# Causal masks of attention as a triangle product on VectorE, and the last slot's second-head cast on ScalarE

### Which function is being tuned?

```python
xn = layernorm(x)                                  # x: 16 x 2048 x 1024, float32
q, k, v = heads(xn @ Wq + bq), heads(xn @ Wk + bk), heads(xn @ Wv + bv)   # 16 heads of 64
att = where(tril, q @ k.T / 8, -inf)
o = softmax(att) @ v
s = layernorm(o @ Wo + bo) * gamma + beta
g = silu((silu(xn @ wg.T) * (xn @ wu.T)) @ wd.T)   # hidden 3072, int32 weights / 127
return x + s * g
```

### What was edited?

The mask matmuls are gone, and with them their two constant tiles. In a diagonal step VectorE multiplies the two 128x128 diagonal blocks of each head's exponentials in place by a 0/1 triangle, in one instruction per head, before the cast. In the 12 steps of the last slot that do not touch the diagonal, ScalarE casts the second head, right after the exponentials. The new semaphores `v_mask` and `a_cast` order this.

```diff
+DIAG = [n for n, (qb, i) in enumerate(STEPS) if i >= 2 * qb]
+def on_scalar(g):
+    return g // 20 == 7 and STEPS[g % 20][1] < 2 * STEPS[g % 20][0]
+def scalar_casts(b, g):
+    return sum(on_scalar(n) for n in range(NPOS)) * b + sum(on_scalar(n) for n in range(g))
...
+    tri3 = tri_s[:, :].rearrange("p (j n) -> p j n", j=2)
...
 # TensorE, scores
-                                            stop=m == 2 and not diag, tile_position=(h * 64, 0))
-                            if j == 1 and m == 2 and not diag:
+                                            stop=m == 2, tile_position=(h * 64, 0))
+                            if j == 1 and m == 2:
                                 ins.then_inc(t_sc, 1)
-                    if diag:
-                        for m in range(2):
-                            for h in range(2):
-                                at = h * 1024 + j * 512 + c0
-                                ins = pe.matmul(psc[:, at:at + 128], half_s[R[h], m * 128:(m + 1) * 128],
-                                                mask_s[R[h], m * 128:(m + 1) * 128], start=False, stop=m == 1,
-                                                tile_position=(h * 64, 0))
-                                if j == 1 and m == 1:
-                                    ins.then_inc(t_sc, 1)
...
 # ScalarE, after the two exponentials of a step
+                        if on_scalar(g):
+                            part = slice(512 - n0, 512 + n1)
+                            act.wait_ge(a_exp, G * 2 + 2)
+                            if G > 1:
+                                act.wait_ge(t_av, G - 1)
+                            act.activation(PH[G % 2][1][:, part], PF32[1][:, part], AF.Copy).then_inc(a_cast, 1)
...
 # VectorE
+                        diag = g % 20 in DIAG
                         for h in range(2):
-                            ve.wait_ge(a_exp, G * 2 + h + 1)
+                            if h == 0 or not on_scalar(g):
+                                ve.wait_ge(a_exp, G * 2 + h + 1)
+                            if diag:
+                                tri = PF32[h][:, 512 - n0:512 + n0].rearrange("p (j n) -> p j n", j=2)[:, :, 0:128]
+                                ve.tensor_mul(tri, tri, tri3).then_inc(v_mask, 1)
+                                ve.wait_ge(v_mask, (b * 64 + g // 20 * 8 + DIAG.index(g % 20)) * 2 + h + 1)
                             if G > 1 and h == 0:
                                 ve.wait_ge(t_av, G - 1)
-                            ve.tensor_copy(PH[G % 2][h][:, part], PF32[h][:, part]).then_inc(v_cast, 1)
+                            if h == 0 or not on_scalar(g):
+                                ve.tensor_copy(PH[G % 2][h][:, part], PF32[h][:, part]).then_inc(v_cast, 1)
                         for h in range(2):
-                            ve.wait_ge(v_cast, G * 2 + h + 1)
+                            if h == 1 and on_scalar(g):
+                                ve.wait_ge(a_cast, scalar_casts(b, g) + 1)
+                            else:
+                                ve.wait_ge(v_cast, G * 2 + h + 1 - scalar_casts(b, g))
                             ve.tensor_sub(PL[G % 2][h][:, part], PF32[h][:, part],
                                           PH[G % 2][h][:, part]).then_inc(v_ph, 1)
```

More of the change, by code:

```diff
@@ L156, in build_program @@
     idf_in = nc.dram_tensor("identf", [128, 128], F32, kind="ExternalInput")
-    half_in = nc.dram_tensor("halves", [128, 256], BF16, kind="ExternalInput")
-    mask_in = nc.dram_tensor("masks", [128, 256], BF16, kind="ExternalInput")
+    tri_in = nc.dram_tensor("tri", [128, 256], F32, kind="ExternalInput")
     blk_in = nc.dram_tensor("blocks", [128, 64], BF16, kind="ExternalInput")
@@ L175, in build_program @@
     idf_s = SB("idf_s", [128, 128], F32)
-    half_s = SB("half_s", [128, 256], BF16)
-    mask_s = SB("mask_s", [128, 256], BF16)
+    tri_s = SB("tri_s", [128, 256], F32)
     blk_s = SB("blk_s", [128, 64], BF16)
@@ L225, in build_program @@
     v_cast = SEM("v_cast")
+    a_cast = SEM("a_cast")
+    v_mask = SEM("v_mask")
     v_ph = SEM("v_ph")
@@ L350, in end @@
                 sp.wait_ge(fence, NENG * (f + 1))
-            for dst, src in ((idf_s, idf_in), (half_s, half_in), (mask_s, mask_in),
+            for dst, src in ((idf_s, idf_in), (tri_s, tri_in),
                              (blk_s, blk_in), (cneg_s, cneg_in), (bcols, bqkv_in)):
@@ L595, in scores @@
                     sc = 2 * i + j
-                    diag = sc * 128 >= qb * 512
                     q0 = qb * 512 + 512 - N
@@ L667, in turned @@
                     ins.then_inc(t_xt, 1)
-            pe.wait_ge(ld_const, 96)
+            pe.wait_ge(ld_const, 80)
             for b in range(B_PER_CORE):
@@ L818, in normalise @@
                         prep(b, (4, 6, 12, 14).index(tt))
-            act.wait_ge(ld_const, 96)
+            act.wait_ge(ld_const, 80)
             for b in range(B_PER_CORE):
@@ L1002, in _ @@
             ve.memset(eps_s[:, :], 1e-5).then_inc(v_eps, 1)
-            ve.wait_ge(ld_const, 96)
+            ve.wait_ge(ld_const, 80)
             for b in range(B_PER_CORE):
@@ L1162 @@
     x = f(L0_attn_x)
-    rows = np.arange(128)
-    cols = np.arange(128)
-    halves = np.zeros((128, 256), dtype=np.float32)
-    masks = np.zeros((128, 256), dtype=np.float32)
-    for m in range(2):
-        k = m * 64 + rows % 64
-        halves[:, m * 128:(m + 1) * 128] = k[:, None] == cols[None, :]
-        masks[:, m * 128:(m + 1) * 128] = np.where(cols[None, :] < k[:, None], -32768.0, 0.0)
+    tri = np.triu(np.ones((128, 128), dtype=np.float32))
     blocks = np.zeros((128, 64), dtype=np.float32)
@@ L1192 @@
         identf=np.eye(128, dtype=np.float32),
-        halves=halves.astype(ml_dtypes.bfloat16),
-        masks=masks.astype(ml_dtypes.bfloat16),
+        tri=np.ascontiguousarray(np.concatenate([tri, tri], axis=1)),
         blocks=blocks.astype(ml_dtypes.bfloat16),
```

### What does the profiler show before the change?

How to read it: one execution, slowest core, us unless ns; L and a number is a source line. 1 busy time by engine, 2 the same in 40 slices (tenths; PEclk the granted TensorE clock), 3 DMA queues, 4 the chain that set the end, 5 groups by cost and what they waited for, 6 DMA issues and landing times.

```text
span 4647.6 us, 90108 instructions; the slowest of 8 cores (4629.9 to 4647.6 us)
## 1 busy us (share of the span) xinstructions
PE 4428.4 (95%) x34752; PEld 2711.2 (58%) x34752; DVE 2009.7 (43%) x3105; ACT 1464.8 (32%) x2436; POOL 23.9 (1%) x52
## 2 busy tenths in 40 slices
PE   6999999996999999999999999999879999999998
PEld 4544444443776667766754444444346776667765
DVE  4466666666312222222346666666652222222222
ACT  5344444454211111111334444444541111111111
POOL 0000000000000000000000000000000000000000
PEclk9999999998999999999999999999999999999999
DMA  3222222112554454534521010100035453344542
GB/s 106 46 53 58 53 44 48 31 33 80 171 177 127 132 168 154 177 126 136 182 85 31 24 35 26 31 24 17 21 98 175 155 177 132 132 168 151 177 132 99
DMA packets 188883, 464.29 MB, mean 100 GB/s; under 512 B 22706, under 2 KB 55860, under 8 KB 187700
## 3 DMA queue, kind: packets, MB, share of 16 engines
q1 hardware_dynamic: 186932, 439.67, 29.0%
q0 software_dynamic: 1536, 18.88, 2.5%
HBM read 427.00 MB, written 52.43 MB: 103 GB/s over the span
## 4 chain that ended last, share of the span: by engine, by line
PE 84%; issue 5%; DVE 4%; ACT 4%; DMA 2%; SPq 1%; DVEq 0%; ACTq 0%
PE ps_sc L710 27%; PE ps_j L546 13%; PE ps_sc L724 7%; PE ps_j L743 7%; PE ps_j L557 7%; PE ps_o L638 7%; PE ps_sc L602 6%; PE ps_s L743 3%; PE ps_o L743 3%; PE ps_s L648 3%; DVE arena_r L1042 2%; ACT arena_r L856 2%; DMA arena_r<-scr_gu 1%; PE ps_sc L611 1%; DMA arena_r<-x 0%
## 5 line engine op out<-in xcount | busy, mean ns | idle before, releaser
L710 PE MATMUL ps_sc<-arena_x,arena_r 128*128 128x256 bf16 x12288 | 1356.1, 274 | 34.6 <-DVE arena_r L1094 17.3
L710 PEld LDWEIGHTS ps_sc<-arena_x,arena_r 128*128 128x128 bf16 x12288 | 1205.6, 98 | 185.6 <-issue 38.9
L856 ACT ACTIVATE arena_r<-ps_sc,negm_s 128x1024 f32<-128x1024 f32 (+2 forms) x640 | 598.6, 984 | 953.1 <-PE ps_sc L602 598.0
L1094 DVE SCALAR_TENSOR_TENSOR arena_r<-ps_sc,arena_r 128x256 f32<-128x256 f32 x384 | 162.8, 424 | 1465.1 <-PE ps_sc L710 935.0
L546 PE MATMUL ps_j<-arena_x,arena_r 128*128 128x512 bf16 x3072 | 697.6, 381 | 19.9 <-DVE arena_r L952 16.1
L1039 DVE CAST arena_r<-arena_r 128x1024 bf16<-128x1024 f32 (+2 forms) x640 | 391.0, 613 | 680.6 <-ACT arena_r L856 674.4
L1042 DVE TENSOR_TENSOR arena_r<-arena_r 128x1024 bf16<-128x1024 f32 (+2 forms) x640 | 650.3, 1057 | 0.1
L546 PEld LDWEIGHTS ps_j<-arena_x,arena_r 128*128 128x128 bf16 x3072 | 286.4, 98 | 389.5 <-issue 63.5
L638 PE MATMUL ps_o<-arena_r 128*64 128x512 bf16 (+3 forms) x3840 | 422.2, 356 | 49.7 <-DVE arena_r L1042 43.7
L901 ACT ACTIVATE arena_r<-ps_sc 128x256 f32<-128x256 f32 x384 | 147.2, 384 | 980.8 <-PE ps_sc L710 980.6
L602 PE MATMUL ps_sc<-arena_r 64*128 64x512 bf16 (+3 forms) x3840 | 425.5, 347 | 13.8 <-ACT arena_r L856 13.7
(11 more groups left out here) (69 smaller groups left out, 2360.5 us busy)
## 6 DMA issues: line engine op xcount, KB each, us to landing
arena_r<-scr_gu SPq DMA_DIRECT2D x384, 512.0 KB, 6.8
arena_r<-scr_wd SPq DMA_DIRECT2D x384, 256.0 KB, 2.7
arena_r<-x SPq DMA_DIRECT2D x64, 512.0 KB, 5.2
arena_r<-sums SPq DMA_DIRECT2D x256, 64.0 KB, 2.0
scr_o<-arena_r SPq DMA_DIRECT2D x128, 128.0 KB, 1.9
arena_r<-scr_o SPq DMA_DIRECT2D x32, 512.0 KB, 6.6
y<-arena_r SPq DMA_DIRECT2D x32, 512.0 KB, 2.9
scr_gu<-wgu POOLq DMA_DIRECT2D x24, 512.0 KB, 6.4
```

Source lines behind the costliest of these rows:

```text
L710: ins = pe.matmul(bank[:, 0:BT], GU[n % RING][:, at:at + 128], x_of(dc)[:, tok:tok + BT], start=i == 0, stop=i == 15)
L856: act.activation(PF32[h][:, 512 - n0:512 + n1], psc[:, h * 1024 + 512 - n0:h * 1024 + 512 + n1], AF.Exp, bias=negm_s[:, (u % 2) * 2 + h:(u ...
L1094: ve.scalar_tensor_tensor(HF[hc % 2][:, :], pb[2 + hc % 2][:, 0:BT], 1.0 / 127.0, SIL[hc % 2][:, :], AL.mult, AL.mult).then_inc(v_h, 1)
```

### How long did it take before?

| of the profiled execution | |
|---|---|
| its own time / span in the profile | 4649.23 / 4647.6 us |
| granted TensorE clock, mean of the core | 0.990 |
| TensorE matmul busy | 4428.4 us (95%) |
| VectorE busy | 2009.7 us (43%) |
| ScalarE busy | 1464.8 us (32%) |
| mask matmuls L611 | 1024, 216 ns median |
| casts L1039 (VectorE) | 640, 613 ns mean |
| exponentials L856 (ScalarE) | 640, 984 ns mean |
| subtractions L1042 (VectorE) | 640, 1057 ns mean |

### What did the forecast say?

TensorE was taken to set the pace in the first seven slots and VectorE in the last. From 4650.6 us, -24 + 5 - 8 + 10 = -17 us gave 4634 us, between 4620 and 4650.

### Faster or slower?

The edit hardly moved the run time (-0.4%).

The kernel with the change takes 0.996 of the time before (95% interval 0.9945 to 0.9975): of 4650.9 us, 18.6 us come off. Its profiled execution took 4634.84 us.

A forecast was written before the change was run, and what follows sets the result against it.

The forecast's parts named there:

- The price of a diagonal step's masks: First seven slots, TensorE's path: the eight mask matmuls of a diagonal step cost 0.22 us.
- How many steps get it: First seven slots: 112 of a core's 128 diagonal steps save 0.22 us each, entered as -24 us.
- Growing waits for projection banks: TensorE's waits for VectorE to free projection banks, 16.1 us in one row before, grow by 5 us.
- The product hides where there are pieces: Diagonal steps, first seven slots: the product, 0.4 us a head, 0.8 us a step, mostly hides in VectorE's idle time.
- The last slots come out about even: Last slot of both rows: moved cast gains 8 us over 24 steps, the product costs 10 us over 16 diagonal steps.
- The sum: Whole kernel: -24 + 5 - 8 + 10 = -17 us.
- The way to the other side: VectorE's added 0.8 us delays banks and values, 0.3 us net in most of 128 diagonal steps: 4689 us; slower 0.09.

### Why was the prediction right?

The main cause: the mask matmuls were work on TensorE's path in the six slots (of eight, each a pair of heads) that have a full set of projection pieces, and dropping them takes about 1.6 us off each, 19.0 us over twelve such slots in the two batch rows; the triangle product that replaces them costs next to nothing there (0.5 us over the twelve). With no mask at all such a slot was as short (128.64 us) as with the product (128.69 us); with masks by matmul it was 130.2 us, and it stayed at 130.2 us when only the cast was moved. The other half of the change does not quite cancel: in the last slots the product takes more than the cast gives, and they grew by 3.5 us over both rows.

- **The price of a diagonal step's masks, 0.22 us.** Right. The stretch from a step's first score to its next work went from 0.82 to 0.60 us. Eight matmuls of 128 columns in 0.22 us are one per 27 ns, 4.7 columns a nanosecond, or nearly two in a cycle of the 2.4 GHz that the granted clock of 1.00 stands for. A projection matmul on all 128 rows passes half as many (24 of 512 columns in 5.35 us, 2.3 a nanosecond), which fits two heads, on 64 rows each, running side by side. The Trainium skill (TensorEngine Tiling (Array Packing), Key Properties) says that different tiles of the array can run matmuls in parallel; this trace agrees with its 27 ns.
- **How many steps get it.** Over-sized. The prediction took the 112 diagonal steps of the first seven slots and 24 us. In the first six slots 84 of 96 paid: 84 x 0.22 = 18.5 us of the 19.0. (The second row's six slots also lost 0.7 us with the cast alone, so a few tenths of the 19.0 are not the masks.) The last but one step of each of these slots paid nothing: its freed time became a wait of about 0.26 us of the bound's matmul for VectorE to free a projection bank. In the seventh slot six steps a row paid, but its last step, in a tail without pieces, grew from 3.62 to between 4.65 and 6.15 us with the product and was 3.62 us without it. In the mean over eight cores that slot came out 0.1 us longer a row instead of shorter.
- **Growing waits for projection banks, 5 us.** Over-sized: they did not grow. The wait for the banks of the key and query projections stayed at 16.1 us. The new wait above, 3.5 us in 12 times, is time freed by the masks and not a cost of the product: with the product left out it was 3.2 us. These two misses cancel, which is luck: the prediction had 24 - 5 = 19 us for the first seven slots, and it was 19.0 - 0.2 = 18.8 us.
- **The product hides where there are pieces.** Right in the first six slots. It takes 420 ns, as estimated (0.4 us); VectorE, with 88 us of work in a slot of 128.7 us, has room for it. The prediction counted the seventh slot among these, and there it was wrong: with the product left out the seventh slots were 4.7 us shorter over both rows.
- **The last slots come out about even.** Right within 2 us. The prediction had 8 us gained by the cast and 10 us lost to the product, +2 us. Over all eight cores, the cast alone, with masks by matmul, shortened the last slots by 5.7 us for both rows; the product cost them 9.1 us with the cast on ScalarE; the whole change lengthened them by 3.5 us. Both terms hold the granted clock as well as VectorE's time: at equal clocks the cast gave about 2 us a row (90.6 to 90.9 against 88.6 to 89.2 us, at 0.98) and the product took 3.2 to 3.8 us a row (90.0 to 90.1 against 93.3 to 93.8 us, at 0.96), of 16 x 0.42 = 6.7 us of work a row.
- **The sum.** Predicted were -17 us. The attention stages lost 15.3 us in the mean over the cores, the cores' spans 16.1 us, and the slowest core 18.6 us, with an interval of 11.6 to 25.6 us. The difference between these is not resolved.
- **The way to the other side**, a product that delays banks and values in most diagonal steps, did not happen: leaving the product out shortened none of the first row's first six slots by more than 0.1 us.

### What carries over to other kernels?

Moving a small job from the engine that sets the pace to one with room pays the job's spacing on the pacing engine, not its listed duration: here 0.22 us for eight matmuls that are listed at 216 ns each. Count it only in the steps where that engine waits for nothing afterwards; where the freed time runs into the next wait, as in one of eight diagonal steps here, nothing comes of it. A stage with another bottleneck has to be priced by itself: in the last slot, without projection pieces, the product costs 3 to 5 us a row, and the cast taken from VectorE gives back 2 to 3. Where the granted clock differs from core to core, as it did there, compare stretches over all cores and at equal clocks: one core of each kernel would have shown the last slots as even.

### What did the hardware show beside it?

In the tail of the seventh slot, on the slowest core of the kernel after, TensorE had waited 2.23 us for VectorE's subtraction; then the twelve matmuls of a step's values took 2.45 us instead of 1.33. The timeline of the kernel after and the granted clock of that stretch and of the one before it (columns of the stretches: us from:to, length, busy us by engine, granted clock, DMA share, GB/s):

```profile
1033.20 2.45 PE L641 MATMUL ps_o<-arena_r 128*64 128x512 bf16 x12 [2.23 <-DVE arena_r L1063]
```

```profile
1026.00:1033.00 7.00, 3.91 (x46) 1.90 (x40) 6.73 (x10) 2.59 (x3) 0.00 (x0) 0.99 0.14 40
1033.00:1036.30 3.30, 3.10 (x20) 1.19 (x20) 2.45 (x8) 0.58 (x1) 0.00 (x0) 0.50 0.00 0
```

The granted clock was 0.50, the level of 1.2 GHz, where it had been 0.99 in the seven microseconds before. With the triangle alone, the same work up to there, the clock stayed at 1.00 on one core and this step took 4.65 us instead of 6.10; so of its growth over the 3.62 us before, 1.0 us is VectorE's added work and 1.4 us the clock. The Trainium skill (TensorE: Matmul & The Clock Gate, Part 1) says that an idle engine falls back to 1.2 GHz and a busy one gets 2.4; the row agrees with the two levels. Added waits on a loosely fed engine can thus cost more than their own length, and not in every execution. It is not the change alone that brings this about: the last slot of the kernel before, the same instructions on every core, took 90.6 to 90.9 us at a mean granted clock of 0.98 and 94.5 to 94.9 us at 0.93, a difference of some 4 us.
